# Second attention of a decoder layer: weight loads and first norm moved into cross attention, shift products divided

### What does this kernel compute?

```python
x = x + attn(layernorm(x), ...)                       # "self"
x = x + cross(layernorm(x), ctx_1024, ctx_1024, ...)  # "cross"
z = layernorm(x)                                      # below: the block "ffn"
h = scale1 * layernorm(z) + shift1
z = z + attention(h, wq, wk, wv, wo, bo)              # the second attention
z = z + moe_ff(scale2 * layernorm(z) + shift2, gate_w, w1, w2, w3)   # top 2 of 8 experts
x = x + z
```

### What was edited?

Everything that the second attention reads of its first norm's inputs (three weights, four norm vectors, the gate's weights) is loaded in the middle of cross attention, at sequence 3, to places that nothing else uses then. The statistics, the powers and both norms of sequence 0 are computed within cross attention, on DVE and POOL, at sequences 4, 5 and 7. In the second attention the twelve shift products, which stood before everything on PE, are divided: eight (q, k) stand behind the transposes and ahead of the first projection, four (v) behind the projections of q and k. The column of row numbers in `y_sb` is written later, as the loaded weights lie there. Two buffers change places in memory, and with them two expert loads in order.

```diff
# cross attention, SP
+                def load_ahead():
+                    sp.wait_ge(w_full, 3)
+                    for src, dst in zip((w_next["wq"], w_next["wk"], w_next["wv"]), w_rows):
+                        sp.dma_start(dst, src.rearrange("(c p) n -> p c n", p=P)).then_inc(route["ahead_in"], 16)
+                    for n in ("ln1_scale", "ln1_shift", "ln2_scale", "ln2_shift"):
+                        sp.dma_start(route[n][:], w_next[n].rearrange("(c p) -> p c", p=P),
+                                     allow_slow_non_contiguous=True).then_inc(route["ahead_in"], 16)
+                    sp.dma_start(route["gate"][:], w_next["gate_w"].rearrange("(c p) n -> p c n", p=P)).then_inc(route["ahead_in"], 16)
...
+                        if (c, qt) == (3, 1):
+                            load_ahead()
# cross attention, DVE
+                        if (c, qt) == (4, 3):
+                            next_stats()
+                        if (c, qt) == (5, 3):
+                            next_norm()
+                def next_stats():
+                    dve.wait_ge(out_free, TT)
+                    for t in range(TT):
+                        ins = dve.bn_stats(next_stat[:, t, :], x_sb[:, t, :])
...
+                def next_norm():
+                    dve.wait_ge(ahead_powers, 1)
+                    for t in range(TT):
+                        ins = dve.tensor_scalar(y_sb[:, t, 0:D], x_sb[:, t, :], next_mv[:, t, 0:1], next_root[:, t:t + 1], ALU.subtract, ALU.mult)
+                    ins.then_inc(ahead_steps, 1)
# cross attention, POOL
+                            if (c, qt) == (4, 3):
+                                next_powers()
+                            if (c, qt) == (NSEQ - 1, 2):
+                                next_rows()
+                def next_powers():
+                    pool.wait_ge(ahead_steps, 3)
...
+                def next_rows():
+                    pool.wait_ge(ahead_powers, 5)
+                    pool.wait_ge(ahead_steps, 4)
+                    pool.wait_ge(scores_done, (NSEQ - 1) * TT)
+                    pool.tensor_tensor(next_hn[:], y_sb[:, 0:TT, 0:D], rstd2[:].unsqueeze(2).to_broadcast([P, TT, D]), ALU.mult)
# second attention: hooks stats0, norm1, norm3 of sequence 0 are left out
+                if not first and c + off == 0 and job in AHEAD:
+                    continue
# second attention, PE
+                def fold_shift(which):
+                    pe.wait_ge(ahead_in, AHEAD_IN)
+                    for n in which:
...
+                        if kind == PRO and g == 2 and not first:
+                            fold_shift((0, 1))
+                        if kind == PRO and g == 3 and not first:
+                            pe.wait_ge(fold_steps, QK_BIAS)
+                            fold_shift((2,))
...
-                if not first:
-                    pe.wait_ge(weights_in, W_ALL)
-                    pe.wait_ge(consts_in, C_ALL)
-                    for n in range(3):
-                        for k in range(KC):
-                            for kc in range(KC):
-                                mm = pe.matmul(ctx_ps[:, n * KC + k:n * KC + k + 1], w_loaded[n][:, kc, k * P:(k + 1) * P],
-                                               ln_shift[:, kc:kc + 1], start=(kc == 0), stop=(kc == KC - 1), skip_group_check=True)
-                    mm.then_inc(fold_steps, 1)
# second attention, ACT
-                    for n in range(3):
-                        act.dma_start(w_loaded[n], w[("wq", "wk", "wv")[n]].rearrange("(c p) n -> p c n", p=P)).then_inc(weights_in, 16)
-                act.wait_ge(weights_in, W_ALL)
-                if not first:
-                    act.wait_ge(consts_in, C_ALL)
+                    act.wait_ge(weights_in, W_ALL)
+                else:
+                    act.wait_ge(ahead_in, AHEAD_IN)
# second attention, DVE
+                        if kind == PRO and g == 2 and not first:
+                            dve.wait_ge(fold_steps, QK_FOLDED)
+                            dve.tensor_copy(bias[:, 0:2, :].rearrange("p n k -> p (n k)"), ctx_ps[:, 0:2 * KC]).then_inc(fold_steps, 1)
+                        if kind == PRO and g == (1 if first else 3):
                             if not first:
-                                dve.wait_ge(fold_steps, BIAS_FULL)
-                                dve.tensor_copy(bias[:].rearrange("p n k -> p (n k)"), ctx_ps[:, 0:3 * KC]).then_inc(bias_copied, 1)
+                                dve.wait_ge(fold_steps, V_FOLDED)
+                                dve.tensor_copy(bias[:, 2, :], ctx_ps[:, 2 * KC:3 * KC]).then_inc(bias_copied, 1)
```

More of the change, by code:

```diff
@@ L239 @@
 LAG_ACT, LAG_SPLIT, LAG_STORE = 0, 1, 4
+HN_OFFSET = 48 * 1024
+AHEAD = ("stats0", "norm1", "norm3")
+AHEAD_IN = 8 * 16
 def attention_phase(nc, mem, rest, consts, x_sb, k_rows, values, name, w, x_dram=None, y_sb=None, out_dram=None, route=None):
@@ L279, in attention_phase @@
         q_rows = [early(f"q_rows{g}", [MROWS, HG, SEQ], BF16) for g in range(NG)]
+        hn = early("hn", [P, TT, D])
+        assert mem.at == mem.start + HN_OFFSET + TT * D * 4
+        ctx_tok = early("ctx_tok", [P, TT, D])
         probs = [early(f"probs{i}", [P, PT_OFF[TT]]) for i in range(2)]
-        hn = early("hn", [P, TT, D])
-        ctx_tok = early("ctx_tok", [P, TT, D])
         rest_both = sb("rest32", [P, 2, SEQ])
@@ L290, in attention_phase @@
         sums = sb("sums", [P, TT, HG])
-        w_loaded = [probs[0][:, n * KC * D:(n + 1) * KC * D].rearrange("p (c n) -> p c n", c=KC) for n in range(3)]
+        if first:
+            w_loaded = [probs[0][:, n * KC * D:(n + 1) * KC * D].rearrange("p (c n) -> p c n", c=KC) for n in range(3)]
+        else:
+            w_loaded, ahead_in = route["w_loaded"], route["ahead_in"]
         ctx_t = hn[:].rearrange("p t d -> p (t d)").rearrange("p (c n) -> p c n", c=KC)
@@ L313, in attention_phase @@
         pv_done, ctx_out, sums_done = sem("pv_done"), sem("ctx_out"), sem("sums_done")
-        LN_ALL, POWS = (4, 1) if first else (4, 5)
-        W_ALL, C_ALL = (16 * 6, 16 * 5) if first else (16 * 3, 16 * 7)
+        LN_ALL, POWS, FROM = (4, 1, 0) if first else (4, 5, 1)
+        W_ALL, C_ALL = (16 * 6, 16 * 5) if first else (0, 16 * 2)
         MEMSETS = 2 if first else 1
@@ L321, in attention_phase @@
         fold_steps = sem("fold_steps")
-        BIAS_FULL, BIAS_DONE, FOLD_FULL = (0, 1, 2) if first else (1, 2, 3)
+        QK_FOLDED, QK_BIAS, V_FOLDED, BIAS_DONE, FOLD_FULL = (0, 1, 0, 1, 2) if first else (1, 2, 3, 4, 5)
         stream_done, stream_out = (None, None) if first else (sem("stream_done"), sem("stream_out"))
@@ L415, in _ @@
                     load_x(1, 1)
[L416 to L419, removed]
                 sp.dma_start(wo[:], w["wo"].rearrange("(c p) n -> p c n", p=P)).then_inc(consts_in, 16)
@@ L547, in product @@
                         mm.then_inc(sem_, 1)
+                def fold_shift(which):
+                    pe.wait_ge(ahead_in, AHEAD_IN)
+                    for n in which:
+                        for k in range(KC):
+                            for kc in range(KC):
+                                mm = pe.matmul(ctx_ps[:, n * KC + k:n * KC + k + 1], w_loaded[n][:, kc, k * P:(k + 1) * P],
+                                               ln_shift[:, kc:kc + 1], start=(kc == 0), stop=(kc == KC - 1), skip_group_check=True)
+                    mm.then_inc(fold_steps, 1)
                 def body(c, kind, parity):
@@ L553, in body @@
                     for g, row, key, pvg in slots(c, kind):
+                        if kind == PRO and g == 2 and not first:
[3 more added lines that the diff above has]
+                            fold_shift((2,))
                         if kind == PRO and g == 3:
                             pe.wait_ge(fold_steps, BIAS_DONE)
+                            if not first:
+                                pe.wait_ge(consts_in, C_ALL)
                             product(ctx_ps[:, 0:D], lambda kc: bv_wide[:, kc, :], lambda kc: wo[:, kc, :], fold_steps)
@@ L607, in body @@
                                     if k == 0:
-                                        pe.wait_ge(ln_steps, (b + 1) * LN_ALL)
+                                        wait(pe, ln_steps, (b + 1 - FROM) * LN_ALL)
                                     transposes(out, [hn[:, t, k * P:(k + 1) * P] for t in range(TT)], full)
@@ L745, in load_experts @@
                         act.wait_ge(pv_done, NSEQ * NG)
-                        for e in (3, 4, 7):
+                        for e in (4, 5, 7):
                             load_expert(e)
@@ L957, in body @@
                         if kind == PRO and g == 1:
-                            dve.wait_ge(consts_in, C_ALL)
+                            if first:
+                                dve.wait_ge(consts_in, C_ALL)
+                            else:
+                                dve.wait_ge(ahead_in, AHEAD_IN)
                             for n in range(3):
```

(42 more changed lines are left out.)

38 lines of the change are left out of this document (22 added, 16 removed).

### What did one profiled run look like?

How to read it: one execution, slowest core, us unless ns; L and a number is a source line. 1 busy time by engine, 2 the same in 40 slices (tenths; PEclk the granted TensorE clock), 3 DMA queues, 4 the chain that set the end, 5 groups by cost and what they waited for, 6 DMA issues and landing times. The chain is left out here.

```text
span 1599.8 us, 30521 instructions
## 1 busy us (share of the span) xinstructions
PE 1445.2 (90%) x9786; PEld 1006.4 (63%) x9787; DVE 926.4 (58%) x2169; ACT 795.4 (50%) x1625; POOL 666.7 (42%) x708
## 2 busy tenths in 40 slices
PE   3799999999959999869999999999845999999997
PEld 2455555556538888745555655565424888888886
DVE  3677677776726777648777787777441323333332
ACT  1266566655635555415665566566512444444442
POOL 4245454454212333354547657664431323323332
PEclk9699999999989999969999999999867999999999
DMA  7533333233123435433334434443493333333331
GB/s 131 154 94 97 101 101 93 84 101 98 50 64 102 160 127 167 150 115 110 101 98 131 128 112 124 128 137 106 160 385 71 51 48 50 48 49 53 50 51 22
DMA packets 175109, 168.09 MB, mean 105 GB/s; under 512 B 48528, under 2 KB 159504, under 8 KB 173968
## 3 DMA queue, kind: packets, MB, share of 16 engines
q1 hardware_dynamic: 150896, 130.86, 27.6%
q0 software_dynamic: 13296, 17.09, 6.3%
q10 hardware_dynamic: 10800, 18.63, 3.5%
HBM read 101.53 MB, written 65.87 MB: 105 GB/s over the span
## 5 line engine op out<-in xcount | busy, mean ns | idle before, releaser
L984 DVE TENSOR_REDUCE self_maxes<-self_row 128x1 f32<-128x384 f32 (+3 forms) x352 | 214.2, 637 | 98.0 <-PE self_row L500 96.4
L984 DVE TENSOR_REDUCE ffn_maxes<-ffn_row 128x1 f32<-128x384 f32 (+3 forms) x352 | 216.0, 636 | 88.5 <-PE ffn_row L500 87.2
L672 ACT ACTIVATE ffn_probs<-ffn_key 128x512 f32<-128x512 f32 (+1 forms) x352 | 186.2, 558 | 96.8 <-PE ffn_key L512 93.4
L672 ACT ACTIVATE self_probs<-self_key 128x512 f32<-128x512 f32 (+1 forms) x352 | 185.6, 558 | 96.2 <-PE self_key L512 92.5
L1664 POOL DMA_INDIRECT out_dram<-y_sb,expert_meta x71 | 114.7, 1616 | 278.2 <-DVE y_sb L1756 184.7
L1101 POOL TENSOR_SCALAR_AFFINE_SELECT self_probs<-self_probs 128x512 f32<-128x512 f32 x128 | 80.5, 635 | 162.5 <-ACT self_probs L672 162.4
L497 PE MATMUL self_row<-k_rows,self_q_rows 96*128 96x384 bf16 (+3 forms) x512 | 133.2, 314 | 15.4 <-DMA k_rows<-self_parts 12.3
L497 PE MATMUL ffn_row<-k_rows,ffn_q_rows 96*128 96x384 bf16 (+3 forms) x512 | 131.1, 308 | 17.1 <-DVE ffn_maxes L984 10.0
L1723 ACT ACTIVATE y_sb<-expert_ht 128x512 f32<-128x512 f32 x71 | 42.4, 597 | 202.8 <-PE expert_ht L1686 202.8
L1712 PE MATMUL expert_out<-x_sb,y_sb 128*128 x568 | 134.5, 379 | 0.8 <-ACT y_sb L1723 0.8
L512 PE MATMUL ffn_key<-ffn_q_rows,k_rows 98*128 98x256 bf16 (+3 forms) x512 | 129.1, 306 | 6.2 <-DMA ffn_q_rows<-ffn_max 4.7
(11 more groups left out here) (319 smaller groups left out, 3395.8 us busy)
## 6 DMA issues: line engine op xcount, KB each, us to landing
split_weights<-y_sb SPq DMA_DIRECT2D x64, 256.0 KB, 2.6
hidden_w<-split_weights ACTq DMA_DIRECT2D x8, 2048.0 KB, 14.4
self_q_rows<-self_parts SPq DMA_DIRECT2D x192, 64.0 KB, 2.3
k_rows<-self_parts SPq DMA_DIRECT2D x192, 64.0 KB, 2.3
ffn_q_rows<-ffn_parts SPq DMA_DIRECT2D x192, 64.0 KB, 2.3
k_rows<-ffn_parts SPq DMA_DIRECT2D x192, 64.0 KB, 2.3
y_sb<-sorted_rows SPq DMA_DIRECT2D x71, 128.0 KB, 2.1
y_sb<-in_L_ffn_w_dram SPq DMA_DIRECT2D x32, 256.0 KB, 3.4
```

Source lines behind the costliest of these rows:

```text
L672: act.activation(probs[g % 2][:, at:at + len(heads) * n], key_ps[(u + g) % 2][:, 0:len(heads) * n], ACT.Exp, scale=DK ** -0.5).then_inc(ex ...
L984: dve.tensor_reduce(maxes[g % 2][:, heads[0]:heads[-1] + 1, qt], row_ps[step % ROW_BANKS][:, 0:len(heads) * n].rearrange("p (h n) -> p h n ...
```

### How fast was the old version?

| what | before |
|---|---|
| median of 3 runs (lowest to highest) | 1601.02 us (1600.24 to 1601.12) |
| profiled execution, its span | 1601.58 us, 1599.8 us |
| PE, DVE, ACT, POOL busy, share of the span | 90%, 58%, 50%, 42% |
| last operation of cross attention on DVE (start) | 676.61 us |
| first projection product of the second attention (start) | 692.96 us |
| first score product of the second attention (start) | 711.15 us |
| PE busy, 681 to 710 us; granted clock | 18.46 us of 29; 0.68 |

### What did the forecast say?

A chain of waits, with no engine full, was taken to bound the kernel at the second attention's start, PE again afterwards. Terms -10.3 - 0.5 + 0.8 = -10.0 us gave 1591.0 us, range 1588.3 to 1594.5.

### Did it help?

The edit hardly moved the run time (-0.41%).

The changed kernel takes 1592.95 us (median of five executions, 1592.37 to 1598.64), the kernel before 1601.02 us (median of five): 8.1 us or 0.5% less. The ratio estimated from all executions is 0.9959 with a 95% interval of 0.9941 to 0.9976, that is 6.6 us less (3.8 to 9.4). In a second comparison on one chip (11 executions against 28) the medians were 1595.73 and 1602.42 us, the ratio 0.9961 (0.9950 to 0.9972), 6.2 us less (4.5 to 8.0).

What follows compares the result with a forecast made beforehand.

Steps and rivals of the forecast that it cites:

- The start: Start of the second attention: with weights and norm already there, the first projection starts at about 682.7 us, 10.3 us earlier.
- The clock: First projection of the second attention: up to 1.3 us shorter if TensorE keeps full clock over the shorter pause; counted 0.5.
- The loads and GpSimd's work in cross attention: Cross attention: the eight loads fall into pauses of SP, the powers and rows into pauses of POOL; no cost counted.
- VectorE's work in cross attention: Cross attention: inserted statistics and norm on DVE, which has 10 us in 40 free, cost 0.8 us of PE bubbles.
- The rival: Cross attention: eight loads delay chunk loads on SP's queue, ACT stalls; with DVE's work some 12 us lost, 1603 us; slower: 0.02.

### Why was the prediction right in its direction and wrong in two terms?

**The main cause.** The kernel got faster because the second attention starts earlier against the end of cross attention: its first score maximum stands 25.5 us behind cross attention's last update of x, and stood 35.6 us behind it. These 10.1 us were there in both traces of the changed kernel. They need both parts of the change. With only the loads moved, 0.3 us of it came; with only the norm moved, 3.5 us. Against them stand 5.6 us that cross attention lost to VectorE's inserted work.

**The start (forecast: first projection 10.3 us earlier).** Measured 16.35 - 5.60 = 10.75 us, against the last update of x. The chain was the one that was forecast: ScalarE makes the high parts of the weights, VectorE the low ones, then those of `ht` (the transposed norm), and PE waits for them (2.05 us).

**The clock (forecast: the first projection up to 1.3 us shorter, counted as 0.5 us won). This term failed.** It turned into a loss of 0.6 us. The forecast's condition was a full clock over the shorter pause. The shift products behind the start of the stage did run at full clock (sixteen matmuls in 1.84 us; before, twenty-four took 5.25 us at half clock, granted 0.50). But from 689.6 us, in the pause ahead of the first projection, the granted clock was 0.50. The products of q and k started every 0.43 instead of 0.23 us until 696.5 us, for 5.0 us; before the change that had lasted 3.0 us. From the first projection product to the first score maximum the changed kernel needs 19.9 us in both traces, the kernel before 19.3. So 10.1 of the 10.75 us reach the scores. With VectorE's early work placed elsewhere in cross attention, the half clock lay from 685.7 to 689.1 us and this stretch took 18.8 us; why it differs is open.

**The loads and GpSimd's work in cross attention (forecast: free).** Free: with the loads alone in cross attention, and with the loads, VectorE's work put elsewhere and GpSimd's powers one sequence later, cross attention took 182.3 us, and 182.2 before.

**VectorE's work in cross attention (forecast: 0.8 us). This is the term that failed most.** It cost 5.6 us, in both traces: 1.8 us at the first inserted piece, 2.1 at the second, and 1.6 because TensorE, which had paused 2.18 us for VectorE, then ran at a granted clock of 0.50. The forecast took VectorE's 10 idle us in 40 for room. But this idle time lies at places, 1.4 us ahead of a low part here and there, and the inserted pieces were put where a new sequence begins: there VectorE has a maximum, statistics and three low parts in a row and no pause, and PE needs the last of them. The same pieces, cut and put into the pauses, cost 0.1 us (182.3 us), PE was busy 44.79 of 45 us instead of 40.90, and that kernel took 1591.82 us where the changed one took 1595.73 in the same comparison.

One of the pieces was also longer than its work. Of the four norm operations three took 0.40 us and the first 1.37 us. A GpSimd operation had begun 0.05 us before the first, and the first ended 0.15 us behind it. The same four in the second attention of the kernel before took 0.41 us each. In all four traces with that piece at that place the first took 1.37 to 1.38 us. The four operations (durations as minimum, median and maximum in ns), and then the GpSimd operation in the timeline:

```profile
L1573 DVE TENSOR_SCALAR y_sb<-x_sb,cross_next_mv,cross_next_root x4: 403/404/1374, 640.3 to 642.3; 128x256 f32<-128x256 f32 x4
```
```profile
640.27 1.27 POOL L1598 TENSOR_TENSOR y_sb<-y_sb 128x512 fp32r<-128x512 f32 x1 [6.16 <-ACT y_sb L1477]
```

The Trainium skill, "Trainium Architecture — The Big Picture", section "What this means for kernel authors", says that of the engines' ways into SBUF only the pair that VectorE shares with GpSimd contends, as an exclusive lock and not as a division of bandwidth. The trace agrees: the one operation that met GpSimd's (1.27 us) ended just behind it, 0.97 us late, and the three behind it took their usual 0.40 us. With the norm cut in two and put elsewhere, its first operation met the last 0.3 us of the same GpSimd operation: it took 0.46 us and again ended 0.14 us behind it. No run moved GpSimd's operation alone.

**The sum (forecast: -10.0 us, 1591.0 us).** The stretches in which the change acts give -10.75 + 0.6 + 5.6 = -4.5 us. By the ratios, 6.6 us less were measured in the first comparison (3.8 to 9.4) and 6.2 us in the second (4.5 to 8.0). The -4.5 us lie inside the first interval and at the edge of the second: a gain of about 2 us stands in no trace, and part of it can be scatter. So the forecast came out near the measured time partly by luck. More than half of the gain that it named was lost on the way, the first comparison's median of five (1592.95 us) fell near it all the same, and the second's (1595.73 us) lies above its range.

The granted clock does not settle where the 2 us lie. The 16 executions of the changed kernel had a mean granted clock of 0.9591, the 61 of the kernel before 0.9571. But the change itself moves this mean: in the traces, half clock filled 23.0 us from the last update of x to the first score maximum before and 11.5 us after, and none and 3.4 us of cross attention. That makes (23.0 - 11.5 - 3.4) / 2 = 4.0 us of 1600, or 0.0025. In the two traces of each kernel the means are 0.955 and 0.958 before, 0.957 and 0.957 after, as the passages into cross attention and into the experts together held 75 us of half clock before and 82 to 85 us after.

**The rival (forecast: the eight loads hold up the chunk loads of the experts' weights, 1603 us).** Nothing of it was seen: with the loads alone in cross attention, that stage kept its length. Cross attention did lose by VectorE's work, half as much as the rival needed.

**Dividing the shift products** adds nothing to the start where both the loads and the norm are ahead: with all twelve ahead of the first projection, that projection stood 5.6 us behind the last update of x again, since PE has these 2.05 us to wait in any case. That kernel took 1599.73 us; the traces explain 1.5 of the 4 us more, and the rest is open.

### What carries over to other kernels?

An engine's idle share says nothing about where a piece of work fits. Look in its timeline for the pause itself, in the order in which the engine meets its work, and put the piece right ahead of the operation that waits; in a stage in which TensorE is busy 99%, two pieces of about 2 us in the wrong place cost 5.6 us and in the right place 0.1 us. Where a stage begins with a wait, list all chains that end at its first product: here removing one of two gave 0.3 or 3.5 us, removing both 10.1 us.

### What did the runs show of the hardware that was not expected?

- A pause of 2.18 us of TensorE inside a stage with full clock was followed by a granted clock of 0.50 for some microseconds in all four traces that have this pause. The pause of 1.84 us one sequence earlier was followed by full clock in three of them and by 0.50 in the fourth. The Trainium skill, "TensorE: Matmul & The Clock Gate", Part 1, says that the slow level is the default and activity releases it; the trace agrees so far as the clock fell behind the pause, while TensorE was already working again.
- A VectorE operation on float32 in SBUF that met a GpSimd operation of 1.27 us took 1.37 us instead of 0.40, and ended 0.15 us behind it. In the other direction, with the loads alone moved, a GpSimd product took 3.50 us instead of 1.90 us beside VectorE's work on the weights; that these are one effect was not tried.
- The same program, timed against itself, gave a ratio of 1.0016 with an interval that leaves out 1 (1.0002 to 1.0029). Stretches of the trace returned within 0.1 us where the clock was the same.
